# Third layer norm: sums of gelu's outputs and of their squares by adding DMAs instead of matmuls

**Profiler page.** The page is one execution under the profiler, slowest core; times in us unless marked ns, Lnnn a source line. Parts: engine busy times, 40 slices in busy tenths (PEclk is TensorE's granted clock), DMA queues, the critical chain, the costliest instruction groups (busy, mean ns, idle before and its releaser), DMA issues.

```text
span 1275.0 us, 20001 instructions; the slowest of 8 cores (1266.9 to 1275.0 us)
## 1 busy us (share of the span) xinstructions
PE 1199.6 (94%) x5831; PEld 523.2 (41%) x5831; DVE 1015.5 (80%) x1782; ACT 793.3 (62%) x1244; POOL 29.5 (2%) x44
## 2 busy tenths in 40 slices
PE   3938878999999999999999999999999999999998
PEld 0313333444444444444444444444444444444443
DVE  5798788778968988789868988789878988786643
ACT  4988989625586367845586376844686376843520
POOL 2000013100000000000000000000000000000000
PEclk8958999989999999999999999999999999999999
DMA  9987857421000300011000300011000300000001
GB/s 228 223 276 216 271 166 224 142 63 46 2 9 17 108 2 1 26 51 58 1 4 23 108 1 1 24 52 58 2 1 26 99 9 1 9 34 26 1 25 42
DMA packets 32794, 85.22 MB, mean 67 GB/s; under 512 B 4016, under 2 KB 4016, under 8 KB 32688
## 3 DMA queue, kind: packets, MB, share of 16 engines
q1 hardware_dynamic: 26928, 67.16, 16.9%
q0 software_dynamic: 5760, 16.78, 5.2%
HBM read 71.34 MB, written 16.78 MB: 69 GB/s over the span
## 4 chain that ended last, share of the span: by engine, by line
PE 71%; DVE 12%; issue 7%; ACT 5%; DMA 4%; DVEq 0%; ACTq 0%; SPq 0%; POOL 0%; POOLq 0%
PE gp L459 30%; PE yp L566 25%; PE gp L432 13%; DMA wp_f<-wp 2%; DVE t_q L1118 2%; DMA xb<-x 1%; PE pS L508 1%; DVE acc L1204 1%; DVE tmp L1177 1%; ACT gp L753 1%; DVE mb_t L1054 1%; DVE tmp L1077 1%; DVE tmp L1092 1%; DVE t_q L1111 1%; DVE ln L1094 1%
## 5 line engine op out<-in xcount | busy, mean ns | idle before, releaser
L566 PE MATMUL yp<-g_f,wp_f 128*128 128x512 bf16 x2048 | 455.7, 381 | 2.2 <-DVE tmp L1177 2.2
L459 PE MATMUL gp<-ln,wfc_f 128*128 128x512 bf16 x2048 | 454.4, 382 | 3.3 <-DVE wfc_f L1212 3.3
L459 PEld LDWEIGHTS gp<-ln,wfc_f 128*128 128x128 fp8e4 x2048 | 198.7, 98 | 254.2 <-issue 23.4
L566 PEld LDWEIGHTS yp<-g_f,wp_f 128*128 128x128 fp8e4 x2048 | 200.3, 98 | 248.9 <-issue 12.5
L891 ACT ACTIVATE g_f<-gp 128x512 bf16<-128x512 f32 x256 | 150.3, 593 | 243.9 <-PE gp L459 239.8
L1162 DVE TENSOR_TENSOR qi<-qi,g_f 128x512 f32<-128x512 f32 x210 | 143.4, 683 | 26.6 <-ACT g_f L891 24.4
L432 PE MATMUL gp<-ln,wr_q 128*128 128x512 bf16 x504 | 121.0, 383 | 3.8 <-ACT t_a L757 2.6
L432 PE MATMUL gp<-ln,wi_q 128*128 128x512 bf16 x504 | 119.3, 379 | 5.0 <-DVE t_q L1106 4.9
L744 ACT ACTIVATE gp<-gp 128x1024 f32<-128x1024 f32 x64 | 64.5, 1007 | 41.2 <-PE gp L432 35.9
L1172 DVE TENSOR_SCALAR g_f<-g_f,lnw_pp 128x512 bf16<-128x512 bf16 x256 | 83.4, 345 | 7.5 <-PE pS L508 7.5
L1082 DVE TENSOR_TENSOR ln<-tmp,mb_t 128x512 bf16<-128x512 f32 x114 | 78.3, 687 | 6.8
(11 more groups left out here) (226 smaller groups left out, 1150.3 us busy)
## 6 DMA issues: line engine op xcount, KB each, us to landing
wp_f<-wp SPq DMA_DIRECT2D x32, 512.0 KB, 8.3
y<-xb SPq DMA_DIRECT2D x64, 256.0 KB, 2.3
xb<-x SPq DMA_DIRECT2D x48, 256.0 KB, 3.2
ln<-wp POOLq DMA_DIRECT2D x10, 512.0 KB, 6.4
wp_f<-wp POOLq DMA_DIRECT2D x9, 512.0 KB, 7.4
xb<-x SPq DMA_DIRECT2D x8, 512.0 KB, 8.1
wfc_f<-wfc SPq DMA_DIRECT2D x8, 512.0 KB, 12.1
g_f<-wfc SPq DMA_DIRECT2D x8, 512.0 KB, 17.5
```

What stands on the lines that cost most here:

```text
L459: m = E.matmul(bank(b), wfc_q[:, h * D + d * 128:h * D + (d + 1) * 128], ch(ln[k % 2], d), start=(d == 0), stop=(d == ND - 1))
L566: m = E.matmul(pY[b][:, :], wp_q[:, (d * NH + kh) * 128:(d * NH + kh + 1) * 128], ch(g_sb, kh), start=(kh == 0), stop=(kh == NH - 1))
```

**Starting point.**

| what | value |
|---|---|
| time, median of 3 | 1277.86 us (1275.22 to 1278.70) |
| the profiled execution's own time | 1276.52 us |
| its span on the slowest core | 1275.0 us |
| spans of the 8 cores | 1266.9 to 1275.0 us |
| TensorE matmul busy | 1199.6 us (94%) |
| VectorE busy | 1015.5 us (80%) |
| ScalarE busy | 793.3 us (62%) |
| GpSimd busy | 29.5 us (2%) |
| chain that ended last, by engine | PE 71%, DVE 12%, issue 7%, ACT 5%, DMA 4% |

**Task.**

```python
x = x + attn(layernorm(x), W_r, W_i, lambd)     # gates r, i; h_t = a_t*h_{t-1} + b_t along t
h = layernorm(x) @ absmean(W_fc).T              # 1024 -> 4096, ternary weights
h = gelu(h)
h = layernorm(h, ln_w, ln_b)                    # "third norm": mean and variance over 4096
x = x + h @ absmean(W_proj).T                   # 4096 -> 1024
```

**Patch.** For tiles 1 to 7, `stat3` is gone. GpSimd issues DMAs from SBUF to SBUF, each over two chunks (128x1024 bf16 in, 128x1024 f32 out): the first copies, the others add. 13 of them sum chunks 0 to 25 of gelu's outputs into `r3_t`, 9 sum the squares of chunks 0 to 17 into the half of `ln_f` that isn't in use; each waits for the one before it on the same sum. VectorE adds the other 14 squares and 6 outputs, folds the DMAs' two halves in (`fold_sq`, `both_g`, `sums_of_g`). All 32 squares are now made by ScalarE, one chunk behind gelu. `gscale` waits for the DMA that has read its chunk, in place of the matmuls, and the sum over the partitions takes four full matmuls (`gather3`). Three small loads share one semaphore.

```diff
+G_BY_DMA = 26
+SQ_BY_DMA = 18
+SQ_FOLD = 23
+    def sq_pair(i):
+        if i == 8:
+            return stx[:, :]
+        if i in (2, 5):
+            return tmp[:, T:2 * T].bitcast(BF16)
+        return gsq[:, (i % 3) * 2 * T:(i % 3 + 1) * 2 * T]
+    def sq_sums(k):
+        return ln_f[(k + 1) % 2][:, D:2 * D]
     def gsq_free(E, k, h):
+        elif h < 4:
+            E.wait_ge(p_bc[3], k)
+        elif h < 6:
             E.wait_ge(v_ev, k * ND)
+        elif h < 16:
+            E.wait_ge(d_sq, 16 * ((k - 1) * (SQ_BY_DMA // 2) + h // 2 - 2))
+        elif h < SQ_BY_DMA:
+            E.wait_ge(p_bc[1] if k + 1 < NSUP else p_bc[2], k + 1 if k + 1 < NSUP else k)
...
     def gpsimd(E):
+        for k in range(1, NSUP):
+            for i in range(G_BY_DMA // 2):
+                E.wait_ge(a_gelu, k * NH + 2 * i + 2)
+                if i == 0:
+                    E.wait_ge(v_ev, k * ND)
+                    E.dma_start(r3_t[:, :], g_sb[:, 0:2 * T]).then_inc(d_g, 16)
+                else:
+                    E.wait_ge(d_g, 16 * ((k - 1) * (G_BY_DMA // 2) + i))
+                    E.dma_start(r3_t[:, :], g_sb[:, 2 * i * T:(2 * i + 2) * T], accum_op=ALU.add).then_inc(d_g, 16)
+                if i >= SQ_BY_DMA // 2:
+                    continue
+                E.wait_ge(a_gs, (k - 1) * NH + 2 * i + 2)
+                if i == 0:
+                    E.wait_ge(p_fc, k * NH)
+                    E.dma_start(sq_sums(k), sq_pair(0)).then_inc(d_sq, 16)
+                else:
+                    E.wait_ge(d_sq, 16 * ((k - 1) * (SQ_BY_DMA // 2) + i))
+                    E.dma_start(sq_sums(k), sq_pair(i), accum_op=ALU.add).then_inc(d_sq, 16)
     # TensorE
-        def spread3(k):
+        def gather3(k):
+            for n, b, parts in ((1, pQ, gsq), (2, pS, g_parts)):
+                E.wait_ge(a_ghi, 2 * k - 2 + n)
+                E.wait_ge(v_g, 3 * k - 2 + n)
+                for j in range(2):
+                    m = E.matmul(b[:, :], ones_bf[:, :], ch(parts, j), start=(j == 0), stop=(j == 1))
     # ScalarE, feed
-                if k and h % 2:
+                if k and h:
+                    square3(k, h - 1)
     # VectorE
+        def fold_sq(k):
+            E.wait_ge(d_sq, 16 * k * (SQ_BY_DMA // 2))
+            for n in range(2):
+                E.wait_ge(v_ssq, n_ssq(k, SQ_FOLD - 2) + n)
+                E.tensor_tensor(sum_sq, sum_sq, ch(sq_sums(k), n), ALU.add).then_inc(v_ssq, 1)
+        def both_g(k):
+            E.wait_ge(d_g, 16 * k * (G_BY_DMA // 2))
+            step(E.tensor_tensor(rs3_t, rs3_t, rm3_t, ALU.add))
+        def sums_of_g(k):
+            left = iter(range(NH - 4 - behind(k), NH))
+            E.wait_ge(v_step, late_sum[-1])
+            E.tensor_tensor(rs3_t, rs3_t, ch(t_a, 0), ALU.add).then_inc(v_g, 1)
+            for _ in range(3):
+                gscale(k, next(left))
+            E.wait_ge(a_ghi, 2 * k - 1)
+            E.tensor_tensor(ch(gsq, 1), sum_sq, ch(gsq, 0), ALU.subtract).then_inc(v_g, 1)
+            gscale(k, next(left))
+            E.wait_ge(a_ghi, 2 * k)
+            E.tensor_tensor(ch(g_parts, 1), rs3_t, ch(g_parts, 0), ALU.subtract).then_inc(v_g, 1)
+            for h in left:
+                gscale(k, h)
         def gscale(k, h):
-            if h % 4 == 0:
-                E.wait_ge(p_st3, k * 8 + h // 4 + 1)
+            if k:
+                if h < G_BY_DMA:
+                    E.wait_ge(d_g, 16 * ((k - 1) * (G_BY_DMA // 2) + h // 2 + 1))
+                E.wait_ge(a_gs, (k - 1) * NH + h + 1)
+            elif h % 4 == 0:
+                E.wait_ge(p_st3, h // 4 + 1)
         # feed
-                if k and h >= 2:
-                    add_g(k, h - 1)
-                if k == 0 or h % 2 == 0:
+                if k and h >= SQ_BY_DMA + 3:
+                    add_sq(k, h - 2)
+                if k and h == SQ_FOLD:
+                    fold_sq(k)
+                if k and h > G_BY_DMA + 1:
+                    late_add(k, h - 1)
+                if k and h == 31:
+                    both_g(k)
+                if k == 0:
                     gsquare(k, h)
```

More of the change, by code:

```diff
@@ L148, in n_ln2, with n_ssq @@
     return c // 2 + 1 if k == 0 else 4 + (k - 1) * 8 + c + 1
+def n_ssq(k, h):
+    return (k - 1) * (NH - SQ_BY_DMA + 1) + h - SQ_BY_DMA + (2 if h > SQ_FOLD - 2 else 0)
 def build_nc():
@@ L209, in build_nc @@
     g_parts = rm3_t.bitcast(BF16)
-    sum_g = qi[:, :].bitcast(F32)
+    sum_sq = qi[:, :].bitcast(F32)
     g_sb = g_f[:, :].bitcast(BF16)
@@ L230, in build_nc @@
     d_x = [[sem(f"d_x{k}{c}") for c in range(ND)] for k in range(2)]
-    d_lam, d_lnw, d_lnb = sem("d_lam"), sem("d_lnw"), sem("d_lnb")
+    d_small = sem("d_small")
     d_wr = [sem(f"d_wr{e}") for e in range(ND)]
@@ L235, in build_nc @@
     d_re = {z: sem("d_r" + z) for z in dict.fromkeys(RELOAD.values())}
+    d_g, d_sq = sem("d_g"), sem("d_sq")
     d_y = [sem(f"d_y{d}") for d in range(ND)]
@@ L267, in build_nc @@
     v_q, v_qm, v_b, v_scan, v_x1 = sem("v_q"), sem("v_qm"), sem("v_b"), sem("v_scan"), sem("v_x1")
-    v_sg, v_glo, a_ghi = sem("v_sg"), sem("v_glo"), sem("a_ghi")
+    v_ssq, v_g, a_ghi = sem("v_ssq"), sem("v_g"), sem("a_ghi")
     v_gs, v_sc, v_ev0, v_ev = sem("v_gs"), sem("v_sc"), sem("v_ev0"), sem("v_ev")
@@ L303, in build_nc @@
     late = lambda k: 8 if k == 0 else 0
-    def gsq_at(k, h):
-        n, b = h % 4, ("GRGSRGSG" if k else "GABGABGR")[h // 4]
-        if b == "S":
-            return (stx, stq)[n // 2][:, n % 2 * T:n % 2 * T + T]
+    def sq_pair(i):
[4 more added lines that the diff above has]
+        return gsq[:, (i % 3) * 2 * T:(i % 3 + 1) * 2 * T]
+    def gsq_at(k, h):
+        if k and h >= SQ_BY_DMA:
+            return ch(gsq, (h - SQ_BY_DMA) % 4)
+        if k:
+            return ch(sq_pair(h // 2), h % 2)
+        n, b = h % 4, "GABGABGR"[h // 4]
         if b in "AB":
@@ L324, in gsq_free @@
                 E.wait_ge(p_st3, q - 2)
-        elif q == 0:
-            E.wait_ge(p_st3, k * 8)
-        elif q == 1:
+        elif h < 4:
+            E.wait_ge(p_bc[3], k)
+        elif h < 6:
             E.wait_ge(v_ev, k * ND)
[L329 to L333, removed]
+        elif h < 16:
+            E.wait_ge(d_sq, 16 * ((k - 1) * (SQ_BY_DMA // 2) + h // 2 - 2))
+        elif h < SQ_BY_DMA:
+            E.wait_ge(p_bc[1] if k + 1 < NSUP else p_bc[2], k + 1 if k + 1 < NSUP else k)
+        elif h < SQ_BY_DMA + 4:
+            E.wait_ge(d_sq, 16 * ((k - 1) * (SQ_BY_DMA // 2) + 7 + (h - SQ_BY_DMA) // 2))
         else:
-            E.wait_ge(p_st3, k * 8 + (0, 0, 1, 0, 2, 3, 4, 6)[q])
+            E.wait_ge(v_ssq, n_ssq(k, max(h - 4, SQ_BY_DMA + 1)))
     behind = lambda k: 6 if k else 1
-    ST3_AT = {6: (0,), 10: (1,), 18: (2, 3), 26: (4, 5)}
     ST3_AT_0 = {4 * b + 4 + 1: (b,) for b in range(7)}
@@ L356, in sync @@
             E.dma_start(xb[0][:, c * T:(c + 2) * T], Xd[0, :, c * T:(c + 2) * T]).then_inc(d_x[0][c], 16)
-        E.dma_start(lam_pp[:, :], LAM[:, :]).then_inc(d_lam, 16)
-        E.dma_start(lnw_pp[:, :], LNW[:, :]).then_inc(d_lnw, 16)
-        E.dma_start(lnb_pp[:, :], LNB[:, :]).then_inc(d_lnb, 16)
+        E.dma_start(lam_pp[:, :], LAM[:, :]).then_inc(d_small, 16)
+        E.dma_start(lnw_pp[:, :], LNW[:, :]).then_inc(d_small, 16)
+        E.dma_start(lnb_pp[:, :], LNB[:, :]).then_inc(d_small, 16)
         for h in range(NH):
@@ L497, in gather, with stat3 @@
             m.then_inc(p_bc[which], 1)
[L499 to L502, removed]
+        def stat3(b):
+            E.wait_ge(v_gs, 4 * b + 4)
             if b == 0:
[L504 to L511, removed]
+                E.wait_ge(a_mb[2], 1)
+                E.wait_ge(v_var[2], 1)
             for n in (0, 2):
-                for first, src in ((0, lambda j: ch(g_sb, 4 * b + j)), (64, lambda j: gsq_at(k, 4 * b + j))):
+                for first, src in ((0, lambda j: ch(g_sb, 4 * b + j)), (64, lambda j: gsq_at(0, 4 * b + j))):
                     for j in (n, n + 1):
@@ L527, in feed @@
                 fc_group(k, h)
-                for b in (ST3_AT if k else ST3_AT_0).get(h, ()):
-                    stat3(k, b)
+                if k == 0:
+                    for b in ST3_AT_0.get(h, ()):
+                        stat3(b)
                 if k == 0 and h == 30:
@@ L585, in cw_mm @@
             m.then_inc(p_cw, 1)
-        def spread3(k):
-            E.wait_ge(v_mix[3], k + 1)
+        def gather3(k):
+            E.wait_ge(a_mb[2], k + 1)
             E.wait_ge(v_var[2], k + 1)
             if k == 0:
+                E.wait_ge(v_mix[3], 1)
                 spread(3, rs3_t, pS, pQ)
                 return
[L593 to L597, removed]
+            for n, b, parts in ((1, pQ, gsq), (2, pS, g_parts)):
[3 more added lines that the diff above has]
+                    m = E.matmul(b[:, :], ones_bf[:, :], ch(parts, j), start=(j == 0), stop=(j == 1))
+            m.then_inc(p_bc[3], 1)
         E.wait_ge(v_one, 1)
@@ L621, in tensor @@
                 if e == 0:
```

(90 more changed lines are left out.)

**Predicted.** The prediction took TensorE to set the pace from tile 1. Removing 15.4 us of `stat3` and adding 1.5 us for a fourth matmul gave -14 us, 1264 us, range 1256 to 1290, with the rest off the path.

**Effect.** The edit cost 4.1% of the run time.

The changed kernel takes 1329.97 us, median of 5 runs (1327.61 to 1332.12), against 1278.7 us for the kernel before, also of 5: the ratio is 1.041 with a 95% interval of 1.0394 to 1.0426. It is 4% slower. The traced execution spans 1328.4 us on its slowest core.

A forecast was written before the change was run, and what follows sets the result against it.

The forecast's parts named there:

- What goes from TensorE: TensorE's chain from tile 1: `stat3` blocks go, 15.4 us in seven tiles; a fourth full matmul adds 1.5 us; sum -14 us.
- ScalarE with all the squares: ScalarE's 16 more squares a tile: gelu and square 1.22 us a chunk against TensorE's 1.74; fits closely, stalls 0 to 3 us.
- The adding DMA: Each DMA inside SBUF, 256 KB of input, expected to land in 3 to 4 us against 3.5 us for two groups.
- My nearest row: Profile row for the landing estimate: 512 KB from HBM on the same queue, 6.4 us to land, other transfers beside it.
- A lag of some microseconds is hidden: DMA chain's lag costs nothing: `gscale` runs ten chunks behind; sums are needed only two gate steps after the last group.
- The strongest way to the other side: 6 us per DMA: 13 take 78 us against 56; VectorE waits in `both_g`, TensorE 10 us a tile; 1340 us; slower 0.24.

**Why the prediction was wrong.**

The main cause: the adding DMAs don't keep TensorE's pace, and the buffers that they hold come free too late for the next tile's norms. In the changed kernel (1329.97 us, 1.041 of the one before) each took 4.0 us to land and the next was issued 4.57 us after it, while two chunks come every 3.46 us. In one tile of the trace TensorE waited 6.6 us for this and lost some 2 us more at a lower clock; the whole loss against the kernel with short DMAs is 66 us, some 9 us for each of seven tiles. With the same program and all of these DMAs at a quarter of their width (2.5 us to land) the kernel took 1264.1 us; at half the width (3.0 us) 1266.88 us; as full-width copies that add nothing (2.9 us) 1267.04 us.

- **What goes from TensorE: about right.** I forecast -14 us: 15.4 us of statistics matmuls gone, 1.5 us of one more full matmul a tile. With the DMAs at a quarter of the width the kernel was 0.9908 of the one before, -11.7 us by 1276.87 us, and a tile took 142.1 instead of 144.2 us. The changed kernel itself never showed this gain.
- **ScalarE with all the squares: it fits, with stalls somewhat larger than allowed.** The kernel with the DMAs at a quarter of the width, 1264.1 us, has the same squares in the same order. I allowed 0 to 3 us for stalls before the sum over partitions; there TensorE waited 4.3 us in all, for VectorE's two roundings. Without these stalls the gain of that kernel would be about 16 us, an estimate from 11.7 and 4.3, so that the forecast of 14 us is met in part by two small misses against each other.
- **The adding DMA: this step failed.** I wrote that inside SBUF it would take "3 to 4 us, which just holds the pace". The 4.0 us measured lie at the edge of that, but they don't hold the pace: 4 us is more than the 3.5 us I had set beside it, and about 0.5 us from landing to the next issue was left out of the sum. My forecast of 1264 us put nothing in for it, and the runs put 66 us there. Thirteen such steps, begun 5.2 us into the feed when the buffer comes free, end 65.6 us after the feed's start (894.7 to 960.3 us in the trace), where a feed lasts 56 us. At full width only a copy would have kept the pace. My nearest row was a plain copy; what an addition adds to it I did not ask.
- **"A lag of some microseconds is hidden": failed too.** I looked at `gscale`, which runs ten chunks behind, and at the sums, needed two gate steps after the feed. But a DMA also holds its source. VectorE's norms for the next tile need `tmp` back at group 15, when the DMA of the sixth pair of squares, which lies there, has yet to land: VectorE waited 39.7 us for it in all. ScalarE waited 55.3 us for the buffers of other squares, VectorE adds those squares in between the norms, and TensorE waited 35.9 us for the norms. Moving the sixth pair to another buffer brought next to nothing, 1327.41 us, as ScalarE's wait stayed (56.7 us).
- **The two chains are one.** I took each sum's DMAs by themselves. With only the outputs' DMAs short the kernel took 1314.91 us, with only those of the squares 1316.28 us. GpSimd issues them in turn and each waits for its predecessor, so one long chain slows both; the short ones, too, then took 4.0 us to land.
- **The strongest way to the other side** was the one that came. I gave it 1340 us by a landing of 6 us. That 1340 lies near the measured 1330 is in part luck: it needed no more than 4.0 us, and the main place to stall was not `both_g` (8.8 us in all, 6.9 of them in the last tile) but the norms.
- **What I didn't count:** after the stall for the norms TensorE's granted clock stood at 0.50 (the 1.2 GHz level) in each of six tiles, and in the tile read closely eight matmuls took 3.6 us in place of 1.89.

On a copy: the Trainium skill, "DMA: Bandwidth & Descriptors", section "Anatomy of one DMA — SWDGE (gpsimd) path", puts a DMA issued by GpSimd at about 2.0 us and its bytes over 436 GB/s. For 512 KB that is 3.2 us, an estimate; the copies took 2.9 us, so the trace about agrees; the adding ones took 4.0 us, more than that sum.

On adding: the Trainium skill, "Collectives: The Full Stack", section "The bandwidth ceiling: the fold count and why AG ≠ RS ≠ AR", says of ReduceScatter over a ring of cores that it is slower than AllGather not through the adding but because the addition needs two source reads. The runs here, within one core, agree in direction (4.0 against 2.9 us to land, 387 against 302 us of the DMA engines' time for the same bytes written), and they don't tell the reading from the adding.

**What to carry to other kernels.**

Before work goes to a chain of dependent transfers, compare the full step, landing plus the time to the next issue, with the interval at which the data comes; a deficit of 1 us a step is 13 us after 13 steps, and slack hides it only once. Price the operation itself: an adding DMA is not a copy. And list every buffer that a late transfer holds, sources as well as sums, with who needs it next: here two buffers of squares stalled their users before the end of the chain did, and freeing one of them brought next to nothing.

**What the runs showed of the hardware.**

- Adding DMAs within SBUF from bf16 to f32 landed in 2.5, 3.0 and 4.0 us for 128, 256 and 512 KB: about 2.0 us and 0.5 us for each 128 KB, an estimate from these three. A copy of 512 KB took 2.9 us.
- Issuing an adding DMA kept GpSimd busy 0.86 us at each of the three widths, and about 1.1 us when it came right behind another; a copy 0.53 us.
- An adding DMA of 128 KB issued right behind one of 512 KB took 4.0 us to land instead of 2.5.
- In each of the six tiles with a stall before the gates, the granted clock was 0.50 right behind the stall, where the last matmuls before it had 1.00.
